# Mixture of experts inside a two-layer kernel: router logits as jobs of their own, and expert weights split in the course of the expert tiles

## The edit

- Eight short jobs, "logit" (transpose, split of the rows, 6 matmuls with the gate's weights), stand first, for the first half's token tiles; the first routing follows them (position 8, as before). The other eight logit jobs follow four shared jobs and are mixed with shared ones, two to one; the second routing is at position 24, and eight shared jobs stand behind it. Logit jobs end at their first product. Each token tile is now transposed and split twice.
- Positions ahead of the expert tiles: 36 (20 before).
- The eight expert weight units are split at positions 33, 35, ..., 47 instead of 9 to 16; the expert tiles begin at position 36, and TensorE waits for unit 1 + j/2 at the even tiles j below 16 instead of for all units at once. For that each expert is given at least one tile (the limit -1 in place of 0 in a table of constants); 47 tiles a half are still run.
- The last norm steps stand at four positions in a row (9 to 12). The first half's scatters come two at each of these, and the other 24 at position 13. As before 8 of the second half's scatters stand ahead of the tiles, and the rest come one per position.
- The functions `at` and `work` keep two counts, of all jobs and of those that aren't logit jobs.

```diff
@@ -884,24 +884,42 @@
     BRANCH, X = 0, 1
     WID = NE + TOPK
     NP = max(z - a for a, z in PARTS) * 2
-    jobs = [("shared", t // 2, t) for t in range(NT)] + [None] * LY
+    middle = 2 * PARTS[0][1]
+    jobs = [("logit", t // 2, t) for t in range(middle)]
+    extra = [("logit", t // 2, t) for t in range(middle, NT)]
+    shared = [("shared", t // 2, t) for t in range(NT)]
+    EARLY = 4
+    jobs += shared[:EARLY]
+    del shared[:EARLY]
+    while extra:
+        jobs += extra[:2] + shared[:1]
+        del extra[:2], shared[:1]
+    second_route = len(jobs)
+    jobs += shared + [None] * LY
     first_tile = []
     for q, part in enumerate(PARTS):
         first_tile.append(len(jobs))
         jobs += [("tile", q, j) for j in range(most_tiles(part))]
-    index = {}
+    index, whole = {}, {}
     for pos, job in enumerate(jobs):
         if job:
             index[pos] = len(index)
-    TOTAL = len(index)
+            if job[0] != "logit":
+                whole[pos] = len(whole)
+    TOTAL = len(whole)
     POSITIONS = range(len(jobs) + LY)
 
     def at(pos, lag):
         pos -= lag
         return (index[pos], *jobs[pos]) if pos in index else None
 
-    def tile_number(i):
-        return i - NT
+    def work(pos, lag):
+
+        pos -= lag
+        return (whole[pos], *jobs[pos]) if pos in whole else None
+
+    def tile_number(g):
+        return g - NT
 
     def tile_index(q, j):
         return NT + sum(most_tiles(p) for p in PARTS[:q]) + j
@@ -1003,28 +1021,45 @@
             else:
                 eng.wait_ge(y_added[i % ADDS], 16 * ((i - NT) // ADDS + 1))
 
+        def rows_used(eng, i):
+
+            pos = [p for p in index if index[p] == i][0]
+            if jobs[pos][0] == "logit":
+                eng.wait_ge(log_done, jobs[pos][2] + 1)
+            else:
+                eng.wait_ge(up_done, whole[pos] + 1)
+
         def unit(u, width):
             a = NE if u == 0 else 2 * (u - 1)
             return slice(a * width, (a + (1 if u == 0 else 2)) * width)
 
         def unit_position(u):
-            return 2 * PARTS[0][1] + u
+            return first_tile[0] + (2 * u - 5 if u > 2 else 2 * u - 5)
 
         def routing_position(q):
-            return 2 * PARTS[q][1]
+            return (middle, second_route)[q]
+
+        def norm_steps(pos):
+
+            if pos < middle:
+                return [LJOB + pos // 2] if pos % 2 == 0 else []
+            k = LJOB + middle // 2 + pos - middle - 1
+            return [k] if LJOB + middle // 2 <= k < NSEQ + LNORM else []
 
         def scatters(pos):
 
-            turns = [p for p in range(routing_position(0) + 1, NT, 2)]
-            if pos in turns:
-                each = TOPK * 2 * (PARTS[0][1] - PARTS[0][0]) // len(turns)
-                k = turns.index(pos)
+            each, turns = 2, NSEQ + LNORM - LJOB - middle // 2
+            first = TOPK * 2 * (PARTS[0][1] - PARTS[0][0])
+            k = pos - middle - 1
+            if 0 <= k < turns:
                 return [(0, n) for n in range(k * each, (k + 1) * each)]
+            if k == turns:
+                return [(0, n) for n in range(turns * each, first)]
             every = TOPK * 2 * (PARTS[1][1] - PARTS[1][0])
             early = every // 4
-            if pos == NT + LY - 1:
+            if pos == first_tile[0] - 1:
                 return [(1, n) for n in range(early)]
-            n = early + pos - first_tile[0] - 1
+            n = early + pos - first_tile[0]
             return [(1, n)] if early <= n < every else []
 
         def parts_tail(pos):
...
@@ -1144,14 +1179,14 @@
             for k in range(LJOB):
                 norm_step(k)
             for pos in POSITIONS:
-                if pos % 2 == 0 and LJOB + pos // 2 < NSEQ + LNORM:
-                    norm_step(LJOB + pos // 2)
                 for q, n in scatters(pos):
                     scatter(q, n)
+                for k in norm_steps(pos):
+                    norm_step(k)
                 if pos == first_tile[0] + LY:
                     for i in range(NT - ADDS, NT):
                         row_out(pool, i)
-                if (job := at(pos, LY)) and job[1] == "tile":
+                if (job := work(pos, LY)) and job[1] == "tile":
                     add_rows(job[0], job[2], job[3])
                 for q, k in parts_tail(pos):
                     tail_step(q, k)
@@ -1190,14 +1225,15 @@
                 norm_step(k)
             unit_high(0)
             for pos in POSITIONS:
-                if pos % 2 == 0 and LJOB + pos // 2 < NSEQ + LJOB:
-                    norm_step(LJOB + pos // 2)
+                for k in norm_steps(pos):
+                    norm_step(k)
                 if job := at(pos, LT):
                     i, r = job[0], job[0] % 2
                     act.wait_ge(t_done, i + 1)
-                    wait(act, up_done, i - 1)
+                    if i >= 2:
+                        rows_used(act, i - 2)
                     act.copy(xt[:, r, 0, :], xt_ps[r][:, 0:D]).then_inc(x_high, 1)
-                if job := at(pos, LY):
+                if job := work(pos, LY):
                     i, r = job[0], job[0] % ADDS
                     act.wait_ge(down_done, i + 1)
                     if i >= ADDS:
...
@@ -1370,25 +1406,26 @@
                 norm_step(k)
             unit_low(0)
             for pos in POSITIONS:
-                if pos % 2 == 0 and LJOB + pos // 2 < NSEQ + LSTAT:
-                    norm_step(LJOB + pos // 2)
+                for k in norm_steps(pos):
+                    if k < NSEQ + LSTAT:
+                        norm_step(k)
...
@@ -1450,10 +1487,12 @@
                     i, r = job[0], job[0] % 2
                     wait(pe, x_low, i - 1)
                     if job[1] == "shared":
-                        pe.wait_ge(xn_ready, i + 1)
-                        src = m.rows[:, i * ROW:i * ROW + D]
+                        src = m.rows[:, job[3] * ROW:job[3] * ROW + D]
+                    elif job[1] == "logit":
+                        pe.wait_ge(xn_ready, job[3] + 1)
+                        src = m.rows[:, job[3] * ROW:job[3] * ROW + D]
                     else:
-                        n = tile_number(i)
+                        n = tile_number(i - NT)
                         pe.wait_ge(x_in[n % RING], 16 * (n // RING + 1))
                         src = xin[:, n % RING, 0:D]
                     for kt in range(KT):
@@ -1462,34 +1501,36 @@
                     if job[1] == "tile":
                         if job[3] == 0:
                             pe.wait_ge(table_ready, job[2] + 1)
-                        at_table = tile_number(i)
-                        offsets[i] = pe.value_load(table[0:1, at_table:at_table + 1], min_val=0, max_val=NE - 1)
-                if job := at(pos, LU):
-                    i, r = job[0], job[0] % 2
-                    pe.wait_ge(x_low, i + 1)
+                        at_table = tile_number(i - NT)
+                        offsets[i - NT] = pe.value_load(table[0:1, at_table:at_table + 1], min_val=0, max_val=NE - 1)
+                if (job := at(pos, LU)) and job[1] == "logit":
+                    pe.wait_ge(x_low, job[0] + 1)
+                    for q in range(1, len(PARTS)):
+                        if job[3] == 2 * PARTS[q][0]:
+                            pe.wait_ge(rank_read, q)
+                    split_rows(log_ps[:, job[3], :], job[0] % 2, lambda of, kt: gate[:, of, kt * NE:(kt + 1) * NE], True).then_inc(log_done, 1)
+                if job := work(pos, LU):
+                    i, r, x = job[0], job[0] % 2, at(pos, LU)[0]
+                    pe.wait_ge(x_low, x + 1)
                     wait(pe, product_ready, i - 1)
-                    if i == NT:
-                        pe.wait_ge(w_low, UNITS)
                     if job[1] == "shared":
-                        for q in range(1, len(PARTS)):
-                            if i == 2 * PARTS[q][0]:
-                                pe.wait_ge(rank_read, q)
-                        split_rows(log_ps[:, i, :], r, lambda of, kt: gate[:, of, kt * NE:(kt + 1) * NE], True).then_inc(log_done, 1)
                         if i == 0:
                             pe.wait_ge(w_low, 1)
-                        split_rows(up_ps[r][:, 0:2 * HE], r, lambda of, kt: up[of][:, NE * UPW + kt * 2 * HE:NE * UPW + (kt + 1) * 2 * HE], True
+                        split_rows(up_ps[r][:, 0:2 * HE], x % 2, lambda of, kt: up[of][:, NE * UPW + kt * 2 * HE:NE * UPW + (kt + 1) * 2 * HE], True
                                    ).then_inc(up_done, 1)
                     else:
+                        if job[2] == 0 and job[3] < NE and job[3] % 2 == 0:
+                            pe.wait_ge(w_low, 2 + job[3] // 2)
                         e = offsets[i]
-                        split_rows(up_ps[r][:, 0:2 * HE], r, lambda of, kt: up[of][:, ds(e * UPW + kt * 2 * HE, 2 * HE)], True).then_inc(up_done, 1)
-                if job := at(pos, LH):
```

(16 more changed lines are left out.)

## What the kernel has to compute

```python
logits = jnp.einsum('ed,btd->bte', gate_w, x)
scores = jax.nn.sigmoid(logits) + gate_b
weights, indices = jax.lax.top_k(scores, TOP_K)          # TOP_K = 4, 16 experts
weights = weights / weights.sum(-1, keepdims=True)
shared_out = jax.nn.silu(x @ w1_shared) * (x @ w3_shared) @ w2_shared
one_hot = jax.nn.one_hot(indices, n_experts, dtype=x.dtype)
router_probs = (weights[..., None] * one_hot).sum(-2)
h1 = jnp.einsum('btd,edc->btec', x, w1_routed)           # c = 176
h2 = jnp.einsum('btd,edc->btec', x, w3_routed)
h3 = jax.nn.silu(h1 * h2)
experts_out = jnp.einsum('btec,ecd->bted', h3, w2_routed)
routed_out = jnp.einsum('bted,bte->btd', experts_out, router_probs)
return shared_out + routed_out
```

## Where the time went without the edit

| | |
|---|---|
| median of 3 runs | 1265.51 us (1263.15 to 1275.71) |
| profiled execution, its own time | 1264.4 us |
| its span in the profile | 1263.1 us |
| busy over the span: TensorE, VectorE, ScalarE, GpSimd | 77%, 72%, 55%, 50% |
| mixture: first transposed token tile | 480.57 us |
| first routing on VectorE | from 514.90 us |
| second routing on VectorE | from 572.57 us |
| first expert tile transposed | 595.13 us |
| last expert tile's last step on VectorE | 853.33 us |

### Its profile

The page is one execution under the profiler, slowest core; times in us unless marked ns, Lnnn a source line. Parts: engine busy times, 40 slices in busy tenths (PEclk is TensorE's granted clock), DMA queues, the critical chain, the costliest instruction groups (busy, mean ns, idle before and its releaser), DMA issues. The chain is left out here.

```text
span 1263.1 us, 23536 instructions
## 1 busy us (share of the span) xinstructions
PE 976.9 (77%) x6698; PEld 838.3 (66%) x6698; DVE 914.6 (72%) x2691; ACT 699.5 (55%) x1813; POOL 637.6 (50%) x596
## 2 busy tenths in 40 slices
PE   3389999999999976673878988890694678775895
PEld 2279999999999965562767877780482344442674
DVE  4789999999999966877656677773464566754464
ACT  5357777777777645462656666561520354555453
POOL 5567777777777744386686666664200011111032
PEclk9779999999999996666999999895795666786897
DMA  6098000000000018123567776564263132301001
GB/s 225 1 267 226 1 0 0 0 0 0 0 0 0 0 25 331 44 103 119 119 129 116 111 137 116 101 95 88 92 228 108 53 91 55 97 7 76 5 25 43
DMA packets 83369, 102.00 MB, mean 81 GB/s; under 512 B 9925, under 2 KB 73176, under 8 KB 82904
## 3 DMA queue, kind: packets, MB, share of 16 engines
q1 hardware_dynamic: 66680, 80.00, 21.2%
q0 software_dynamic: 16608, 21.01, 10.4%
HBM read 51.47 MB, written 49.22 MB: 80 GB/s over the span
## 5 line engine op out<-in xcount | busy, mean ns | idle before, releaser
L1133 POOL DMA_INDIRECT sums<-y,token_ids x94 | 146.3, 1557 | 73.2 <-ACT y L1210 51.2
L739 POOL TENSOR_TENSOR probs<-probs,inv 128x256 f32<-128x256 f32 (+1 forms) x128 | 125.9, 1003 | 100.3 <-DVE inv L767 100.3
L1428 PE MATMUL up_ps<-up_high_w,xt 128*128 (+1 forms) x440 | 143.2, 368 | 17.5 <-issue 9.8
L818 DVE TENSOR_TENSOR qpart<-qb,trig 64x512 f32<-64x512 f32 x128 | 136.1, 1063 | 7.8 <-ACT qb L685 4.9
L291 POOL TENSOR_TENSOR r_rstd<-r_ve,minus_half 128x2 f32<-128x2 f32 x24 | 17.1, 714 | 239.3 <-DVE r_ve L279 239.3
L723 ACT ACTIVATE probs<-probs,neg 128x128 f32<-128x128 f32 (+1 forms) x256 | 113.9, 460 | 2.3 <-DVE neg L788 2.3
L1836 PE MATMUL ws_ps<-k_stack,q_stack 50*128 50x256 f32 x256 | 72.3, 410 | 54.0 <-DVE wtop L1928 25.1
L1428 PEld LDWEIGHTS up_ps<-up_high_w,xt 128*128 128x128 f32 x440 | 86.6, 204 | 34.5 <-issue 32.6
L1928 DVE TENSOR_REDUCE wtop<-ws_ps 128x2 f32<-128x512 f32 x128 | 82.7, 687 | 34.6 <-PE ws_ps L1836 34.4
L1909 ACT ACTIVATE wprobs<-wst_ps 128x1024 f32<-128x1024 f32 x64 | 65.4, 1024 | 73.1 <-PE wst_ps L1861 73.0
L1836 PEld LDWEIGHTS ws_ps<-k_stack,q_stack 50*128 50x128 f32 x256 | 50.1, 256 | 77.3 <-DVE wtop L1928 39.0
(11 more groups left out here) (246 smaller groups left out, 3475.9 us busy)
## 6 DMA issues: line engine op xcount, KB each, us to landing
sorted<-blank SPq DMA_DIRECT2D x2, 6227.5 KB, 28.6
shared_space<-sorted SPq DMA_DIRECT2D x94, 132.5 KB
qk_scratch<-wqk SPq DMA_DIRECT2D x16, 512.0 KB, 3.3
q_stack<-qk_scratch SPq DMA_DIRECT2D x96, 64.0 KB
k_stack<-qk_scratch SPq DMA_DIRECT2D x96, 64.0 KB
up_raw<-in_up SPq DMA_DIRECT2D x8, 704.0 KB, 10.3
sums<-blank SPq DMA_DIRECT2D x2, 1152.0 KB, 29.5
codes<-in_codes SPq DMA_DIRECT2D x1, 2304.0 KB, 8.8
```

The source lines that it names most:

```text
L739: ins = pool.tensor_tensor(probs[:, j % 4, :, cols], probs[:, j % 4, :, cols], inv[:, j % 4, t:4:2].rearrange("p (u o) -> p u o", o=1).to_ ...
L818: ins = dve.tensor_tensor(qpart[a:a + 64, :].rearrange("p (u t) -> p u t", u=2), qb[z:z + 64, r, :].rearrange("p (u t) -> p u t", u=2), w[ ...
L1133: pool.indirect_dma_start(m.io["sums"][q][j % 2], bass.IndirectOffsetOnAxis(ids[:, tile_number(i) % 8:tile_number(i) % 8 + 1], 0), y[:, i ...
L1428: mm = pe.matmul(out, xt[:, r, part, kt * P:(kt + 1) * P], weights(of, kt), start=kt == 0 and (part, of) == (0, 0), stop=last and kt == KT ...
```

## Timing with the edit

The kernel now needs 0.58% more time.

The changed kernel takes 1270.26 us (median of 20 runs, 1262.14 to 1278.41) and the kernel before 1263.96 us (20 runs): a ratio of 1.0058, 95% interval 1.0036 to 1.0080. The change costs 6 to 7 us. The profiled execution took 1270.47 us, its span is 1269.1 us; the one of before took 1264.4.

The account below looks back on a forecast made before the run. No engine was taken as full ahead of the tiles, where TensorE and VectorE share the path; VectorE chained to ScalarE bounds the first twelve tiles. 1265.5 - 9 + 13 gave about 1269 us, 8 in 10 between 1249 and 1284.

Parts of the forecast that it names:

- What the path ahead of the tiles saved: Ahead of the expert tiles: 106 us for the new path where it was 114.6, so 8 to 9 us saved.
- The first half's logits: At the start of the path ahead of the tiles: 17 us for these logit jobs, where it was 34.
- The stretch between the routings: Between the two routings: eight logits and about eight shared tiles in 30 us, bound by TensorE, where it was 42.
- The last eight shared jobs and the drain: Behind the second routing: 21 us for the last eight shared tiles, 8 for drain and first load.
- the wait of 14.86 us for the first rows: TensorE's wait for its first rows, counted in the 114.6 us ahead of the first expert tile.
- What the tiles lost: First twelve expert tiles: six of the eight splits stand there and cost 1.1 us a tile, 13 us more.
- The cadence: Expert tiles with splits: VectorE 6.9 us a pair at best, about 8.6 with waits on ScalarE, 4.3 a tile.
- The forecast's fast case: TensorE at full clock between and after the routings, head 24 us shorter: about 1252 us; faster by over 1% had 0.25.
- What set the pace in these tiles: First twelve expert tiles: VectorE's split waits for ScalarE's rounding, which waits for VectorE's product; before, GpSimd set 3.2 us a tile.
- That GpSimd couldn't make it up later: Expert tiles: GpSimd's interleaved scatters stay tied to the same tiles, so the 13 us can't be regained later.
- The forecast's way to slower: Splits chain ScalarE and VectorE at 5 us a tile, TensorE's clock lower (+22 us), head gains 4: 1284 us; over 1% slower 0.28.

## Review

### Why the prediction was right, and which terms of its sum were off

The forecast was 1269 us, no change over 1%, as the sum of about 9 us gained ahead of the expert tiles and 13 us lost in the first twelve of them. Measured were 1270.26 us, 0.58% more than before.

**Main cause.** Two things make the result. First, moving the weight splits is an even trade within some 3 us: with the splits alone moved behind the routings, in the old order of jobs, the first expert tile came 12.6 us earlier (582.56 for 595.13; 2.6 of them stood already at the first routing, before the moved splits could act), the tenth add came at the same time as before (635.65 for 635.31), and the kernel took 1264.76 us, ratio 1.0017 (0.9985 to 1.0049). In the new order, too, the kernel takes as long with early splits (1270.93 us) as with late ones (1270.26). Second, the new order of jobs brings the second routing 13 us forward (549.33 for 562.40, both with late splits), of which the expert tiles get nothing, as it puts eight shared jobs behind that routing: the first expert tile then comes at 588.58, 6 us later than with the old order and the same splits. With those eight jobs moved ahead of the second routing, and nothing else but a wait for their rows added, the tile came at 581.64, and the kernel took 1262.05 us, ratio 1.0009 (0.9981 to 1.0037). That run still transposes each token tile twice, so the doubled work isn't what costs. So the added time comes from the place of the shared jobs; the late splits neither gain nor lose much. By medians the order costs 5.5 us (1270.26 less 1264.76), the place of the eight jobs 8.2 (1270.26 less 1262.05); the intervals of the ratios overlap slightly in both pairs, but the profiles show the same 6 us at the first tile and 4.3 at the tenth add, and with early splits the new order was slower than before as well (1.0031, 1.0001 to 1.0062).

**What the path ahead of the tiles saved: 9 forecast, 6.5 measured.** The first half's logits took 17 us as forecast (479.78 to 497.22), a routing 15, also as forecast. The stretch between the routings was put at 30 us and took 36 (513.4 to 549.3), with TensorE busy for 28.4 of them at a granted clock of 0.79. The last eight shared jobs and the drain were put at 29 and took 24. Of the 6.5 us, 0.8 are there because the stage began earlier. The forecast summed these pieces rightly in kind, but it put the saving down to the new order and the missing splits together. The runs show the splits to bring all of it, and the order to take about half of it back. It also counted the splits in the head only as VectorE's work. In the kernel before they also delayed GpSimd: five of its scatters beside splits took 1.54 to 2.36 us in place of 0.96, the norm steps behind them came late, and TensorE waited 6.74 us for the last token tiles' rows at 557.78; with the splits moved it had these rows at 549.38, 8.4 us earlier (2.6 of them gained before the first scatter). One reading is off: the wait of 14.86 us for the first rows ends where the stretch of 114.6 us begins, and is no part of it.

**What the tiles lost: 13 forecast, 11 measured.** The cadence was forecast at 4.3 us a tile from VectorE's work of 6.9 us a pair plus waits, and measured at 3.86 (splits at 610.91 and 618.64): VectorE waits 1.07 us a pair, not 1.7, and works 6.7. The lead of 6.5 us at the first tile fell to 0.9 at its add, since two splits stand in its way (17.1 us from its transpose to its add, 11.5 before), and became a lag of 4.7 at the tenth add: 11.2 us together. The term that a split beside the tiles costs was right in mechanism and 0.4 us a tile too large; where it had twelve tiles lose 1.1 us each, the first tile's passage lost 5.6 us and the nine tiles up to the tenth add another 5.6, 0.6 each.

**The nearness of the total is in part luck.** Gain and loss were each put about 2 us too high, and these errors cancel. The forecast also started from 1265.5 us, where 20 runs gave 1263.96. After the tenth add the lag goes from 4.7 to 4.1 us (22nd add) and to 6.3 us (last add); no run shows where the last 2 us come from. The forecast's fast case, a head shorter by 24 us, adds up to 1254.5 us with its own 13 us lost in the tiles, and not to 1252.

**What set the pace in these tiles.** Said was: VectorE, chained to ScalarE, not GpSimd. In the changed kernel's trace this looks undecided, since GpSimd doesn't wait between its first add and 636 us. With all 32 scatters put ahead of the tiles GpSimd waited 2 to 3 us a tile for outputs, and a pair still took 7.7 to 8.3 us. With ScalarE's part of each split moved one position ahead, VectorE's wait of 1.07 us vanished, one of 2.3 us came up behind it, and a pair took 8.86 us, at a granted clock of 0.69 as at 0.99.

**That GpSimd couldn't make it up later** held too: 19 scatters tied to the tiles' positions kept it at 3.16 us a tile after the splits were over, though it had been idle for 27.4 us ahead of the first add. With the scatters moved into that idle time the kernel took 1260.17 us, 10 us less (ratio to before 0.9982, 0.9944 to 1.0021). The time that the earlier routing opened was on GpSimd, and the change left it unused.

**The forecast's way to slower**, TensorE at its lower clock in the tiles, did not come about. The granted clock was 0.64 from 588 to 600 us and 0.83 from 600 to 610, about as low as in the kernel before for those stretches (0.50 and 0.86), then 1.00 from 610 to 620 and 0.91 from 620 to 640; and at 1.00 the pair of tiles took the same 7.7 us.

### What to carry to other kernels

Bringing a result forward pays only up to the next thing that waits: list what must still follow it (here eight shared jobs) and put that ahead of it, where the engine is being kept busy anyway. When work goes from a serial head into a pipelined loop, price it by the loop of the engines that alternate, in program order, and not by either one's idle time; splitting such a pair of steps over two positions made the waits add up here. And when a stage starts earlier, look for the queue tied to loop positions that could have used the time: its idle stretch is in the trace.

### What the runs showed of the hardware

In the changed kernel's expert tiles GpSimd's indirect scatters took 0.96 to 0.98 us alone and 2.30 to 2.36 us when they began within 0.2 us of a VectorE split (611.09 beside 610.91, 618.76 beside 618.64). The scatter of 611.09 ended at 613.39, 0.24 us after VectorE's second subtraction. In the head it also shows: the first half's scatters with the norm steps between them took 51 us before (527.70 to 578.67) and 43.7 us in the old order without the splits (525.07 to 568.73), where none but the first took over 1.04 us. The last token tiles' rows, which wait for norm steps behind these scatters, came 8.4 us earlier there, 2.6 of them gained before the first scatter; that path is how the splits in the head put off the second routing. The Trainium skill, in "SBUF — State Buffer", section "SBUF: two separate sides", says that VectorE and GpSimd share a pair of SBUF ports as an exclusive lock: a VectorE operation with two SBUF inputs holds it against a GpSimd operation that reads SBUF, and a DMA issued from GpSimd waits for its descriptors while VectorE runs an operation that uses both ports. The lengthened scatters agree with it (2.30 us in place of 0.96); no run here told which of the split's instructions holds the lock.
